# Generator loads issued by GpSimd behind the arrival of W_in, and the matrix exponentials' second round behind the first spread

**Profile.** How to read it: one execution, slowest core, us unless ns; L and a number is a source line. 1 busy time by engine, 2 the same in 40 slices (tenths; PEclk the granted TensorE clock), 3 DMA queues, 4 the chain that set the end, 5 groups by cost and what they waited for, 6 DMA issues and landing times. The chain is left out here.

```text
span 479.2 us, 7256 instructions; the slowest of 8 cores (467.5 to 479.2 us)
## 1 busy us (share of the span) xinstructions
PE 377.7 (79%) x2416; PEld 300.1 (63%) x2416; DVE 344.9 (72%) x607; ACT 307.5 (64%) x704; POOL 250.6 (52%) x241
## 2 busy tenths in 40 slices
PE   2099646678789679998978999695698997898992
PEld 2067544556677557776756876574476876677781
DVE  2167999934768798799799969988997976433233
ACT  1237744679997497997569688668257581384721
POOL 2004352766579556948856764786267683223200
PEclk9999896879888777888777697999979999799997
DMA  6993210213121000000000000000000000000000
GB/s 162 234 225 27 83 53 36 88 55 122 44 88 45 0 0 2 1 1 1 1 3 1 0 2 18 5 0 1 1 1 1 23 3 1 0 2 23 0 1 23
DMA packets 21825, 16.52 MB, mean 34 GB/s; under 512 B 9622, under 2 KB 18972, under 8 KB 21788
## 3 DMA queue, kind: packets, MB, share of 16 engines
q1 hardware_dynamic: 19340, 13.96, 11.0%
q10 hardware_dynamic: 2448, 2.10, 1.4%
HBM read 15.00 MB, written 1.05 MB: 34 GB/s over the span
## 5 line engine op out<-in xcount | busy, mean ns | idle before, releaser
L759 PE MATMUL hp<-xn,w1h 128*128 128x256 f16 x512 | 96.9, 301 | 9.2 <-issue 6.7
L552 POOL TENSOR_TENSOR y<-y,ring 128x512 f32<-128x512 f32 x63 | 80.8, 1283 | 39.9 <-DVE ring L1374 39.7
L494 POOL TENSOR_TENSOR hid<-full,hid 128x512 f16<-128x512 f32 x56 | 66.0, 1180 | 63.6 <-ACT hid L1011 63.2
L1010 ACT ACTIVATE full<-hp,b 128x256 f32<-128x256 f32 x128 | 61.4, 479 | 49.3 <-PE hp L759 48.2
L1368 DVE TENSOR_TENSOR_SCAN ring<-ring,state,u_bank 128x256 f32<-128x256 f32 x96 | 68.3, 735 | 4.7 <-issue 0.4
L759 PEld LDWEIGHTS hp<-xn,w1h 128*128 128x128 f16 x512 | 52.8, 108 | 26.2 <-issue 8.2
L1011 ACT ACTIVATE hid<-hp,b 128x256 f16<-128x256 f32 x128 | 61.5, 480 | 0.0
L1362 DVE TENSOR_TENSOR u_bank<-dtx,bc_bank 128x512 f32<-128x512 f32 x64 | 44.1, 689 | 17.1 <-PE bc_bank L644 17.0
L911 ACT ACTIVATE ring<-dts,neg_a 128x256 f32<-128x256 f32 x128 | 55.1, 499 | 1.6
L759 PE MATMUL hp<-xn,w1l 128*128 128x256 f16 x256 | 55.3, 302 | 0.0
L780 PE MATMUL ep<-weh,hid 128*128 128x256 f16 x192 | 48.1, 288 | 3.9 <-DVE na L1272 3.9
(11 more groups left out here) (243 smaller groups left out, 804.2 us busy)
## 6 DMA issues: line engine op xcount, KB each, us to landing
stg<-in_L_ffn_ew_dram SPq DMA_DIRECT2D x12, 512.0 KB, 3.6
stg<-in_L_ffn_aw_dram SPq DMA_DIRECT2D x4, 512.0 KB, 6.7
xr<-in_L_attn_x_dram SPq DMA_DIRECT2D x4, 256.0 KB, 11.6
ring<-in_L_wmod_dram SPq DMA_DIRECT2D x1, 1024.0 KB, 9.5
out_dram<-nr SPq DMA_DIRECT2D x4, 256.0 KB, 2.1
ring<-in_L_wmod_dram SPq DMA_DIRECT2D x1, 512.0 KB, 6.7
ring<-in_L_attn_W_in_dram SPq DMA_DIRECT2D x1, 512.0 KB, 7.9
hid<-in_L_ffn_gens_dram ACTq DMA_DIRECT2D x2, 256.0 KB, 8.4
```

The lines of the kernel that those rows point to most:

```text
L494: G.tensor_tensor(hidl[:, j % 4, mm, :], full[:, p % FULL, :, :], hidh[:, j % 4, mm, :], ALU.subtract).then_inc(s_hlo_p, 1)
L552: G.tensor_tensor(y[:, sc % 2, :, :], y[:, sc % 2, :, :], product(i), ALU.add).then_inc(s_y, 1)
L759: last = M(o, wpart[:, k, ms], xpart[:, k, :], start=(i == 0), stop=(i == 5))
L1010: A(full[:, p % FULL, tile, :], src, ACT.Gelu, bias=b1[:, h:h + 1], scale=1.0 / WS)
```

**Timings so far.**

| | before |
|---|---|
| time, median of 2 runs | 478.09 us (474.84 to 481.35) |
| profiled execution, time | 480.76 us |
| its span, slowest core | 479.2 us (cores 467.5 to 479.2) |
| busy in the span: PE / DVE / ACT / POOL | 79% / 72% / 64% / 52% |
| PE, DVE, ACT busy in 0 to 10 us | 1.94, 2.57, 1.69 us |
| the same in 10 to 20 us | 2.69, 0.31, 0.17 us |
| the same in 20 to 30 us | 6.00, 3.73, 5.02 us |
| the same in 30 to 40 us | 8.34, 7.09, 5.09 us |
| the same in 70 to 80 us | 3.47, 9.69, 1.55 us |
| bytes moved by DMA in 10 to 20 and 20 to 30 us | 222 and 279 GB/s |
| mean granted TensorE clock, die 0 and die 1 | 0.916 and 0.868 |

**Task.**

```python
mod = silu(c) @ wmod                        # six rows: sa, ca, ga, sb, cb, gb
h = layernorm(x) * (1 + ca) + sa
# Mamba block
x_ssm, x_gate = split(h @ W_in + b_in)
xc = silu(causal_conv4(x_ssm) + conv_b)
Bm, Cm = split(xc @ W_bc + b_bc)
dt = softplus(xc @ W_dt + b_dt)
state = state * exp(dt * A) + dt * xc * Bm  # 16 states, scan over tokens
y = sum_n(state * Cm) + xc * D
x = x + ga * layernorm(h + (y * silu(x_gate)) @ W_out + b_out)
# feed-forward
xn = layernorm(layernorm(x) * (1 + cb) + sb)
abel = gelu(xn @ aw1 + ab1) @ aw2 + ab2
nonabel = moe_top2_of_6(xn)
for i in range(4):
    nonabel = nonabel @ expm(gens[i])       # the generators, 256 x 256 each
gate = sigmoid(concat(abel, nonabel) @ gc_w + gc_b)
x = x + gb * (h2 + abel * (1 - gate) + nonabel * gate)   # h2 = layernorm(x) * (1 + cb) + sb
```

**Patch.** The eight loads of the four generators and of their transposes leave ScalarE's stream, where they stood after mod_col and before the wait for W_in. They are now in GpSimd's stream, in slot -16, behind a wait for the loads of W_in and its small parameters (s_ld_in). The list FILL is changed: round 0 of the exponentials stands in slots -11, -10, -6 and -5 (before: -11, -10, -6, -4); round 1 stood in slots -3 to -1 and now has two units in slot -1, behind spread 0, and two in slot 0. From slot 0 on there are three units in a slot up to slot 13 and two in slots 14 to 17 (before: two in each third slot, three in the others).

```diff
--- before.py
+++ after.py
@@ -248,8 +248,7 @@
         UNITS = [(rd, i) for rd in range(NR) for i in range(NROT)]
         FILL, CHAIN = {}, {NS + 2 + j: (j,) for j in range(NROT)}
         left = list(UNITS)
-        for slot, count in [(-11, 1), (-10, 1), (-6, 1), (-4, 1), (-3, 1), (-2, 2), (-1, 1)] \
-                + [(slot, 3 if slot % 3 else 2) for slot in range(NS + 2)]:
+        for slot, count in [(-11, 1), (-10, 1), (-6, 1), (-5, 1), (-1, 2)] + [(slot, 3 if slot < 14 else 2) for slot in range(NS + 2)]:
             FILL[slot], left = FILL.get(slot, []) + left[:count], left[count:]
         assert not left
 
@@ -473,6 +472,11 @@
                 g.wait_ge(done, count + 1)
                 G.tensor_tensor(rs[:], rs[:], neg_half[:], ALU.pow).then_inc(done, 1)
 
+            def load_matrix(i):
+                with nc.allow_non_contiguous_dma(reason="matrices, once"):
+                    g.dma_start(xm(i, 0), a["L0_ffn_gens"][i].rearrange("(k p) n -> p k n", p=P)).then_inc(s_ld_gens[i], 16)
+                    g.dma_start(xm(i, 1), a["gens_t"][i].rearrange("(k p) n -> p k n", p=P)).then_inc(s_ld_gens[i], 16)
+
             def mod_rows():
                 g.wait_ge(s_row_v, 5)
                 G.tensor_tensor(sign, sign, mtmp, ALU.mult).then_inc(s_row_v, 1)
@@ -522,6 +526,9 @@
                     mod_rows()
                 if slot == -NS:
                     rstd(mv_f, rs_f, s_f_stat, 4, s_f_rstd, 0)
+                    g.wait_ge(s_ld_in, N_LD_IN)
+                    for i in range(NROT):
+                        load_matrix(i)
                 if n == 13 and ff is not None:
                     rstd(mv_f, rs_f, s_f_stat, 4 * ff + 4, s_f_rstd, 2 * ff)
                 if n == 0 and b is not None:
@@ -832,11 +839,6 @@
         def _(act):
             A = nc.scalar.activation
 
-            def load_matrix(i):
-                with nc.allow_non_contiguous_dma(reason="matrices, once"):
-                    act.dma_start(xm(i, 0), a["L0_ffn_gens"][i].rearrange("(k p) n -> p k n", p=P)).then_inc(s_ld_gens[i], 16)
-                    act.dma_start(xm(i, 1), a["gens_t"][i].rearrange("(k p) n -> p k n", p=P)).then_inc(s_ld_gens[i], 16)
-
             loads = [0]
 
             def load_table(func):
@@ -852,9 +854,6 @@
             A(cTh, cT, ACT.Tanh, scale=0.5).then_inc(s_mod_a, 1)
             act.wait_ge(s_mod_pe, 1)
             A(mod_col[:], misc[:, 0:4], ACT.Copy).then_inc(s_mod_a, 1)
-            for i in range(NROT):
-                load_matrix(i)
-
             act.wait_ge(s_ld_in, N_LD_IN)
             A(w_inh[:].rearrange("p k c -> p (k c)"), win_sb, ACT.Copy, scale=WS).then_inc(s_win_hi, 1)
             A(b_gh[:], b_in[:, 2:4], ACT.Copy, scale=0.5).then_inc(s_par_a, 1)
```

**Forecast.** It took the kernel as bound at the start by a chain over all engines, from about 43 us by VectorE. Gains of 2.8 + 0.5 us and about 1 us for earlier loads, 4.3 us, gave 474.0 us, range 467.5 to 480.0.

**Outcome.** Run time went up by 2.2%.

The changed kernel took 488.69 us (median of 11 runs, 485.36 to 494.48) against 477.69 us for the kernel before (10 runs, 474.84 to 481.35). The ratio is 1.0225, 95% interval 1.018 to 1.0269: it is slower by 10 to 11 us.

A forecast was written before the change was run, and what follows sets the result against it.

The forecast's parts named there:

- The loads: Before the first chunk's tanh: moving generator loads frees 9.0 us on ScalarE; dt matmuls start 2.8 us earlier, most is lost.
- The rival that I had written down: At the dt matmuls: GpSimd's generator loads landing near 38 us, not before 33, cost some 5 us: 483 us; no separate chance.
- Moving round 1 takes no work away: On VectorE, busy 9.69 and 9.76 of 10 us from 50 to 70 us: round 1 behind the first spread only reorders work.
- 0 to 1 us: Gain counted for moving round 1: first scan earlier, exponentials later; it enters the sum as 0.5 us.
- The engines carry the early gain to the end: Over all slots: engines go through them in order, so the early gain, 4.3 us in sum, lasts to the end.

**Why the prediction was wrong.**

I predicted 474.0 us (467.5 to 480.0) and gave slower by over 2% a chance of 0.06; the kernel took 488.69 us, 2.25% slower than before.

The main cause is in a part of the change that the prediction never priced: the new counts of exponential units (each 8 matmuls or 4 transposes on TensorE) in slots 4 to 17, three in slots 6, 9 and 12 where there had been two, and two in slots 14, 16 and 17 where there had been three, with the shift of units between slots that follows from it. With the old counts put back from slot 4 on, and all else as changed, the kernel took 478.45 us, ratio 1.0032 (0.9989 to 1.0076), against 1.0225 for the whole change. With the new counts from slot 4 on and the old slots before that, it took 486.59 us, ratio 1.0192 (1.0068 to 1.0315), where the moved loads alone had 0.9909. In the profiles the new counts cost 8.5 and 10.2 us between the first and the last scan step.

**The loads (right).** The step was: ScalarE makes w_inh (W_in in float16) 9.0 us earlier, but only about 2.8 us of it is kept, since the tanh of the first chunk stands behind neg_a, whose loads land no earlier. On the slowest core w_inh came at 11.9 us. In the medians of the cores neg_a started at 28.7 us (before 29.4), the tanh 2.2 us and the end of the first dt eviction 2.8 us earlier (36.7 to 33.9 us); on the slowest core neg_a was later, at 33.2 us. With the loads alone moved the kernel took 478.57 us beside 479.8, ratio 0.9909 (0.985 to 0.9968), step 0 coming 3.5 us earlier. The rival that I had written down, generator loads that land late and hold up the dt matmuls, did not occur: where the dt matmuls waited, they waited for xc of VectorE (2.89 us on the slowest core).

**"Moving round 1 takes no work away" and "0 to 1 us" (wrong, the step that failed).** The step counted the new list as a gain of 0 to 1 us, 0.5 in the sum: it reasoned with the number of takes (operations that use a unit's result) on a saturated VectorE, and treated the new list as a shift of round 1 alone. First, a take has no fixed length: five takes of round 3 of matrix 3, 2.9 us when GpSimd is idle, took 8 to 9 us when they slid one slot into GpSimd's work on the feed-forward weights, and steps 0 to 7 grew from 37.6 to 48.6 us. Second, this growth is mostly not the loss: when GpSimd was made to wait for these takes they were short again, steps 0 to 7 took 43.5 us, and the kernel still took 489.09 us, ratio 1.0265; step 8 waits for the second chunk's front and not for VectorE. The kernel with the loads moved and only the slots up to 3 changed kept 49.1 us up to step 7 and ended at a ratio of 1.0032; beside the 0.9909 of the loads alone, that is about 1.2% for the early slots, and it used up the gain of the loads. Third, and this is most of the loss, the counts of the later slots were in the diff and were passed over. A third unit in slot 9 stands ahead of the spread, the two matmuls that hand VectorE the row of B for its next scan step, and was paid in full, 1.73 us, while VectorE stood idle. In slot 11, whose count did not change, two units of transposes gave way to two of matmuls, and VectorE waited 5.21 us for the spread and not 2.85. The two matmul units that left slot 16 had run while TensorE waited for GpSimd anyway (0.44 us of idling before the output projection became 4.11 us), so nothing came back for them, and the projection behind the longer idling ran at a granted clock of 0.60 and not 1.00.

**"The engines carry the early gain to the end" (right for the loads alone, no help here).** Step 0 came 3.9 us earlier, and the 14.0 us lost between the steps were carried to the end as faithfully: 14.0 - 3.9 = 10.1 us, against a measured 10 to 11.

What stays open: the early slots alone and the late slots alone do not add up exactly in the steps (4.4 + 10.2 against 12.9 us for both over the loads alone), so the two halves overlap by 1.7 us; why steps 0 to 7 still took 43.5 us and not 37.6 with the takes short was not taken apart; and how the 8.5 to 10.2 us divide between the third units, the exchange of transposes for matmuls, the idling before the projection and the lower clock after it was read from the traces of single slots and not tried apart.

**What to carry to other kernels.**

When filler work is dealt out over the slots of an in-order pipeline, price every slot whose filler changes, in number or in kind, by what follows it there; a changed count in one slot moves other units into the slots behind it. Here a unit before a matmul that another engine was waiting for cost its whole length (1.73 us), and units where TensorE waited for GpSimd anyway were free. A list that looks smoother can be worse, since the uneven one may follow the waits. And an operation that became longer is a symptom and not yet a cause: ask whether the next wait ends with it.

**What the runs showed of the hardware.**

- A VectorE operation on two SBUF tensors beside a GpSimd operation took up to 2.25 us in place of 0.68, or 2.23 in place of 0.42; with GpSimd held back the same operations were at 0.69 and 0.42 us again. The first 32 scans, which read u_bank in PSUM as their second tensor, kept their mean of 0.67 us in both kernels (at most 0.69).
- Eight loads of 256 KB took GpSimd 0.72 to 0.96 us each to issue, against 0.4 to 1.8 us on ScalarE on the slowest core (up to 2.87 us on the others). Single issues on SyncE took up to 4.40 us on the slowest core in that stretch, but that is not shown to come from GpSimd: one of 3.11 us began at 4.82 us, before GpSimd had issued a load, and with ScalarE as the issuer there were such issues too (3.17 us on core 3 of the kernel before). The start of neg_a, behind the small loads, spread over 8.6 us between the cores and not 4.2.
- An idle stretch of 4.1 us before eight matmuls of the output projection was followed by a granted clock of 0.60 over them, from 1.00; after 2.8 us of idling ahead of slot 11's units it was 0.69 in the changed kernel (133.4 to 138.5 us) and 0.50 with the old counts (122.9 to 125.3 us).
